# Sums of the query squares in the second layer by block transposition, and exponentials that give their sums

**Profile.** One profiled execution on the slowest core, in us unless ns is written; L12 is line 12 of the kernel. 1 busy time (PEld: TensorE's weight loads), 2 busy tenths in 40 slices (PEclk: granted clock), 3 DMA queues, 4 the chain that ended last, 5 costly groups with the idle time before them and its releaser, 6 DMA issues.

```text
span 1406.6 us, 25980 instructions
## 1 busy us (share of the span) xinstructions
PE 1323.4 (94%) x7400; PEld 1125.6 (80%) x7400; DVE 1050.8 (75%) x2627; ACT 820.9 (58%) x2186; POOL 828.5 (59%) x1028
## 2 busy tenths in 40 slices
PE   6899999999999999999999989899999999999965
PEld 5778888888888888888888777677888888888852
DVE  7676777777767777777677766679777877777898
ACT  3455555555555555555555553476677777777741
POOL 6475474574564664664754454357767667667543
PEclk9999999999999999999999998799999999999976
DMA  4010010010010110110110010111111112111001
GB/s 129 9 61 16 1 61 16 22 38 15 28 39 7 37 30 7 37 30 7 38 37 15 24 44 11 38 45 44 55 45 52 46 36 67 45 35 55 8 1 60
DMA packets 27878, 49.01 MB, mean 35 GB/s; under 512 B 4145, under 2 KB 4401, under 8 KB 27826
## 3 DMA queue, kind: packets, MB, share of 16 engines
q1 hardware_dynamic: 27826, 48.38, 10.9%
HBM read 46.27 MB, written 2.10 MB: 34 GB/s over the span
## 4 chain that ended last, share of the span: by engine, by line
PE 68%; DVE 17%; issue 6%; ACT 5%; POOL 4%; DMA 0%; DVEq 0%; SPq 0%; ACTq 0%; POOLq 0%
PE q_bank L305 9%; PE q_bank L307 8%; PE q_bank L306 8%; PE d_bank L305 5%; PE d_bank L307 5%; PE d_bank L306 5%; PE o_bank L305 3%; PE s_bank L1112 3%; PE o_bank L307 3%; PE o_bank L306 3%; PE t_bank L569 3%; DVE nmx L831 2%; PE s_bank L305 2%; PE s_bank L306 2%; PE s_bank L307 2%
## 5 line engine op out<-in xcount | busy, mean ns | idle before, releaser
L509 POOL TENSOR_TENSOR probs<-probs,rs 128x512 f32<-128x512 f32 x128 | 133.6, 1044 | 297.6 <-DVE rs L844 297.6
L729 ACT ACTIVATE probs<-s_bank,nb,rq 128x320 f32<-128x320 f32 x256 | 156.6, 617 | 171.9 <-DVE nb L835 171.9
L305 PE MATMUL q_bank<-xT_lo,wq_hi 128*128 128x512 f32 x480 | 194.9, 406 | 7.1 <-DVE vc_lo L951 5.3
L307 PE MATMUL q_bank<-xT_hi,wq_hi 128*128 128x512 f32 x480 | 188.4, 393 | 0.0
L306 PE MATMUL q_bank<-xT_hi,wq_lo 128*128 128x512 f32 x480 | 187.6, 391 | 0.0
L321 POOL TENSOR_TENSOR rq<-rq_var,mhalf 128x8 f32<-128x8 f32 x64 | 106.0, 1657 | 91.9 <-DVE rq_var L389 76.3
L889 DVE TENSOR_TENSOR qT_lo<-q_bank,qT_hi 128x512 fp32r<-128x512 f32 x60 | 41.5, 692 | 120.9 <-ACT sq L356 120.9
L305 PEld LDWEIGHTS q_bank<-xT_lo,wq_hi 128*128 128x128 f32 x480 | 90.5, 189 | 31.7 <-DVE vc_lo L951 8.0
L831 DVE TENSOR_REDUCE nmx<-s_bank 128x1 f32<-128x320 f32 x256 | 113.1, 483 | 2.5
L307 PEld LDWEIGHTS q_bank<-xT_hi,wq_hi 128*128 128x128 f32 x480 | 90.4, 188 | 20.5
L306 PEld LDWEIGHTS q_bank<-xT_hi,wq_lo 128*128 128x128 f32 x480 | 90.8, 189 | 17.5
(11 more groups left out here) (372 smaller groups left out, 4301.2 us busy)
## 6 DMA issues: line engine op xcount, KB each, us to landing
raw_a<-in_wq SPq DMA_DIRECT2D x64, 256.0 KB, 2.6
raw_a<-in_wkv SPq DMA_DIRECT2D x32, 256.0 KB, 2.7
raw_o<-in_wo SPq DMA_DIRECT2D x32, 256.0 KB, 2.7
raw_o<-in_wo SPq DMA_DIRECT2D x8, 512.0 KB, 3.8
raw_a<-in_wo SPq DMA_DIRECT2D x8, 512.0 KB, 3.4
xs<-in_x SPq DMA_DIRECT2D x8, 256.0 KB, 4.9
out<-xs SPq DMA_DIRECT2D x8, 256.0 KB, 2.1
fwv<-in_fw SPq DMA_DIRECT2D x4, 256.0 KB, 2.6
```

Of the source, the lines that this page charges most:

```text
L305: pe.matmul(dst, lhs[0], rhs[1], start=start, stop=False)
L307: return pe.matmul(dst, lhs[0], rhs[0], start=False, stop=stop)
L509: pool.tensor_tensor(p2[:, :, 0:256], p2[:, :, 0:256], r2.to_broadcast([P, 2, 256]), ALU.mult)\
L729: act.activation(probs[:, par, j, 0:320], s_bank[j % 2][:, 0:320], ACT.Exp, bias=nb[:, par, j:j + 1], scale=rq[:, head, tile:tile + 1], ac ...
```

**Old kernel.**

| What | Value |
| --- | --- |
| Time, median of 3 | 1403.86 us |
| The profiled execution: its time, its span | 1408.42 us, 1406.6 us |
| TensorE, VectorE, ScalarE, GpSimd busy over the span | 94%, 75%, 58%, 59% |
| The same in the second layer's loop, 1100 to 1150 us, of 50.00 us | 50.00, 39.36, 36.91, 33.55 us |
| Granted TensorE clock in that stretch | 1.00 |
| Chain that ended last, over the span | TensorE 68%, VectorE 17% |
| GpSimd adding the squares, 128x512 (L349), one | 1293 ns |
| GpSimd scaling the probabilities, 128x256 (L1047), one | 615 ns |
| Idle of VectorE before `qT_lo` (L1384), 1100 to 1200 us, 15 of them | 15.5 us, released by ScalarE's squares |

**Computes.**

```python
q = (hidden_states @ Wq.T).reshape(bsz, q_len, H, HD).transpose(0, 2, 1, 3)   # H = 32, HD = 128
...
q = _rmsnorm(q, q_norm_w)       # needs mean(q*q) over the 128 of a head
k = jnp.repeat(k, GROUPS, axis=1)
v = jnp.repeat(v, GROUPS, axis=1)
k = _rmsnorm(k, k_norm_w)
scores = jnp.einsum('bhqd,bhkd->bhqk', q, k) * scale
scores = scores + attention_mask[:, :, :, :kv_len]
probs = jax.nn.softmax(scores.astype(jnp.float32), axis=-1).astype(q.dtype)
out = jnp.einsum('bhqk,bhkd->bhqd', probs, v)
...
return out @ Wo.T
```

**Patch.** In the second layer the squares of a slot are now one activation of 128x512 into `sq[:, 0, :]` in place of two of 64x512. VectorE transposes them in 32 by 32 blocks into `sq[:, 1, :]`, GpSimd adds each run of 32 down to 8 in two steps, and VectorE adds the 8 in the next slot, behind `vw_lo`. TensorE sums the partial sums of two slots with one matmul against `same_lane` in place of eight against `pair_ones`; the variance is then four instructions on 32 partitions in place of one. GpSimd's addition of the two halves of the squares goes. The four exponentials of a slot write their sums to `sm`, and VectorE's sum over `pn1` goes.

```diff
         def turned(L):
 
-            return L.l == 0
+            return True
+
+        def query_turned(dve, L, g, s):
+
+            k = g * SLOTS + s + 4
+            if exists(k, UNITS):
+                dve.wait_ge(L.sq_done, k + 1)
+                wait(dve, L.sq_sum, k)
+                dve.transpose(sq[:, 1, :], sq[:, 0, :]).then_inc(L.sq_turned, 1)
+
+        def query_halved_pool(pool, L, g, s):
+
+            k = g * SLOTS + s + 4
+            if exists(k, UNITS):
+                rows = sq[:, 1, :].rearrange("p (b k) -> p b k", k=QUAD)
+                pool.wait_ge(L.sq_turned, k + 1)
+                pool.tensor_tensor(rows[:, :, 0:16], rows[:, :, 0:16], rows[:, :, 16:32], ALU.add).then_inc(L.sq_half, 1)
+                pool.wait_ge(L.sq_half, k * 2 + 1)
+                pool.tensor_tensor(rows[:, :, 0:8], rows[:, :, 0:8], rows[:, :, 8:16], ALU.add).then_inc(L.sq_half, 1)
+
+        def query_reduced(dve, L, g, s):
+
+            k, pos = g * SLOTS + s + 4, s % 2
+            if exists(k, UNITS):
+                dve.wait_ge(L.sq_half, (k + 1) * 2)
+                wait(dve, L.ssq_mm, query_pair(g, s))
+                dve.tensor_reduce(part_sum[:, pos, :], sq[:, 1, :].rearrange("p (b k) -> p b k", k=QUAD)[:, :, 0:8],
+                                  AX.X, ALU.add).then_inc(L.sq_sum, 1)
...
-                query_fold_pool(pool, L, g, s)
                 query_norm_pool(pool, L, g, s - 1)
                 if exists(u, UNITS):
                     pool.wait_ge(L.rs_ready, u + 1)
                     pool.tensor_tensor(pn1[:, par, :, :], pn1[:, par, :, :],
                                        rs[:, par, :].unsqueeze(2).to_broadcast([P, 4, CTX]), ALU.mult)\
                         .then_inc(L.pn_ready, 1)
+                query_halved_pool(pool, L, g, s)
...
                     for j in range(4):
-                        ins = act.activation(pn1[:, par, j, :], sc1[:, par, j, :], ACT.Exp, bias=nmx[:, par, j:j + 1])
+                        ins = act.activation(pn1[:, par, j, :], sc1[:, par, j, :], ACT.Exp, bias=nmx[:, par, j:j + 1],
+                                             accum_out=sm[:, par, j:j + 1])
                     ins.then_inc(L.exp_done, 1)
...
                     for rows, (hi, lo) in vw_parts(vw, s):
                         ins = dve.tensor_tensor(lo, o_bank[0][rows, :], hi.bitcast(F32), ALU.subtract)
                     ins.then_inc(L.vw_lo, 1)
+                query_reduced(dve, L, *before(g, s))
                 if exists(k, UNITS):
                     head, half = s % 4, (s // 4 + 1) % 2
                     dve.wait_ge(L.sq_done, k + 1)
                     hi, lo = [x[:, head, half * 512:half * 512 + 512] for x in qT]
                     dve.tensor_tensor(lo, query_bank(g, s)[:, :], hi.bitcast(F32), ALU.subtract).then_inc(L.q_lo, 1)
+                query_turned(dve, L, g, s)
                 if s % 2 == 0 and exists(query_pair(g, s - 1), PAIRS_Q):
                     query_var(dve, L, g, s - 1, t_bank[0][:, 256:256 + sum_columns(L)])
                 if exists(u, UNITS):
                     dve.wait_ge(L.exp_done, u + 1)
-                    dve.tensor_reduce(sm[:, par, :], pn1[:, par, :, :], AX.X, ALU.add).then_inc(L.dve_step, 1)
-                    dve.wait_ge(L.dve_step, u * 3 + 3)
                     wait(dve, L.pn_ready, u - 1)
                     dve.reciprocal(rs[:, par, :], sm[:, par, :]).then_inc(L.rs_ready, 1)
```

More of the change, by code:

```diff
@@ L218, in __init__ @@
                 self.q_lo = s("q_lo")
-                self.sq_turned = s("sq_turned") if l == 0 else None
+                self.sq_turned = s("sq_turned")
+                self.sq_half = s("sq_half") if l == 1 else None
                 self.sq_sum = s("sq_sum")
@@ L1349, in slot @@
                     dve.tensor_tensor(raw[:, :, 0, :], raw[:, :, 0, :], x4, ALU.add).then_inc(L.dve_step, 1)
-                    dve.wait_ge(L.dve_step, u * 3 + 1)
+                    dve.wait_ge(L.dve_step, u * 2 + 1)
                     for j in range(4):
@@ L1356, in slot @@
                     ins.then_inc(L.dve_step, 1)
-                    dve.wait_ge(L.dve_step, u * 3 + 2)
+                    dve.wait_ge(L.dve_step, u * 2 + 2)
                     dve.tensor_reduce(nmx[:, par, :], x4, AX.X, ALU.max, negate=True).then_inc(L.nb_ready, 1)
```

**Outcome.** New time over old: 1.0342, so slower.

The changed kernel takes 1452.86 us, the median of 4 runs (1444.82 to 1455.24), where the kernel before takes 1403.38 (4 runs). The ratio is 1.0342, with a 95% interval of 1.0298 to 1.0386: slower by 49.5 us. An execution more than 1.5% above the fastest of its kernel counts as slow, and the ratios are taken without it.

What follows compares the result with a forecast made beforehand. TensorE, 50.00 us busy in 50, was taken to limit the second layer's loop. Each pair gains 0.65 us and loses 2.1 to 2.3, about 1.45 net, 43 us over some 30 pairs: 1446 us, range 1422 to 1466.

Steps and rivals of the forecast that it cites:

- The bound: Second layer's loop: TensorE is the limit, 50.00 us busy in 50, so the change pays only through TensorE.
- The cause: Even slots: TensorE's sum matmul must wait for the previous slot's partial sums, which VectorE makes behind `vw_lo` of the even slot.
- The saving: TensorE's sums of squares: one matmul of about 0.15 us replaces eight taking 0.81 us, 0.65 us less for each pair.
- TensorE's wait for the partial sums: Even slot, before the sum matmul: TensorE arrives at 1145.84, partial sums stand at about 1148.2; 2.1 to 2.3 us lost per pair.
- these cancel: `vw_lo` ends about where it did: Chain from odd slot's query copy to `vw_lo`: time saved and time added on ScalarE and VectorE balance, leaving its end unchanged.
- The prediction's own terms: Chain up to `vw_lo`: squares save 0.6 us, dropped sum 0.42; transposition adds 0.71, four accumulator reads 0.194 us each.
- The accumulator reads: ScalarE's exponentials: four added reads of 0.194 us each come ahead of the reciprocal.
- the transposition: VectorE's transposing of the squares adds 0.71 us behind `qT_lo`, in the chain to `vw_lo`.
- The reduction of the partial sums: VectorE behind `vw_lo`: takes 0.42 us, like the reduction of `sm`, so partial sums stand at about 1148.2.
- GpSimd's two halvings: GpSimd's adding down of the squares: about 1.0 us, ended before VectorE asks for them.
- some 30 pairs: Steady loop of the second layer: each pair of slots loses about 1.45 us net, 43 us in all, three per cent.
- a slightly lower granted clock: TensorE: its idle gaps may also lower its granted clock a little; no size given.

**Why the prediction was right.**

**The bound.** The prediction had TensorE as the limit of the second layer's loop, with 50.00 us busy in 50. That held: removing VectorE's sum over the probabilities alone left the loop's group of eight slots at 55.2 us and the kernel at 1401.9 us against 1403.8.

**The cause.** It said that TensorE would wait in every even slot for partial sums which VectorE makes behind `vw_lo` of that same slot. This is the main cause of the measured 49.5 us, and it was shown by moving that one reduction ahead of `vw_lo`, with all the new work kept: the kernel fell from 1452.9 to 1414.4 us, which is 38.5 of the 49.5, and the loop's group from 58.6 to 53.8, below the 55.2 of before. The loop then took less than before, so what remains of the loss lies outside it; its cause in this kernel was not tried. With the new squares alone and the exponentials as before the kernel took 1454.0 us.

**The saving.** Eight small matmuls replaced by one were put at 0.65 us for a pair. Measured from the start of the sums to the next transposes it is 0.81 less 0.24, so 0.57 us; the one matmul appears as two records. With the wait nearly gone, the loop did gain: 1.4 us in a group of four pairs, 0.35 in each, as TensorE was still idle for 0.2 us in each.

**The wait was overestimated.** TensorE's wait for the partial sums was put at 2.1 to 2.3 us; it was idle for 1.3 us in a pair (9.1 us in seven). The step that failed is "these cancel: `vw_lo` ends about where it did". Counted from the odd slot's query copy, `vw_lo` began 6.40 us later in the kernel before (1140.01 to 1146.41) and 5.63 us later in the kernel after (1162.56 to 1168.19), so 0.77 us sooner. The prediction's own terms do not cancel either: 0.6 and 0.42 us saved against 0.71 and 0.78 added would make it 0.47 us later.

Two terms were mis-sized. The accumulator reads were counted in full, 4 times 0.194 us, but each overlaps the next exponential: the four exponentials with their reads held the chain for 1.43 us, against 1.07 us for the four without, so they add 0.36 us. And the transposition adds nothing ahead of the reciprocal, because VectorE does it while ScalarE runs those exponentials: it ended at 1164.99, where the reciprocal began. These are the lines of the kernel before that this is read against:

```profile
1141.85 1.07 ACT L1295 ACTIVATE pn<-sc,nmx 128x64 f32<-128x64 f32 x4
...
1143.40 0.18 DVE L1392 RECIPROCAL rs<-sm 128x4 f32<-128x4 f32 x1
...
1145.61 0.39 PE L307 MATMUL q_bank<-xT_hi,wq_hi 128*128 128x512 f32 x1
```

So the reciprocal began 2.43 us behind the query copy (1162.56 to 1164.99), not 3.39 (1140.01 to 1143.40). The reduction of the partial sums itself takes 0.29 us, not 0.42, as it reads half the elements. GpSimd's two halvings took 1.20 us, not 1.0, and still ended 2.5 us before VectorE asked for them.

A pair in the loop therefore lost 0.85 us net (58.6 less 55.2, by four), not 1.45, and the loop's 40 slots gave 17.2 us. The idle time and the saving give nearly this. Before, the sums started 0.23 us behind the start of the last projection matmul (1145.61 to 1145.84), after 1.85 us behind it (1168.18 to 1170.03). That is a delay of 1.62 us where the profile shows 1.46 of idle time, so 0.16 goes on top of the 1.3, and 1.46 less 0.57 is 0.89.

**The edges were left out.** The prediction took all of some 30 pairs as alike. In the written-out slots at the layer's start and end VectorE also rounds the last product's weights; the partial sums come later still, TensorE waits up to 5.2 us, and parts run at a lower granted clock. The first eight slots lost 10.1 us, units 48 to 56 lost 8.3, and the seven steps from unit 56 to 63 lost 4.0. With the rounding cut down in both kernels the first two fell to 4.4 and 4.2 us and the whole difference from 49.5 to 35.0 us. So this overlap costs some 14 us by the medians, and 9.8 by these two stretches of one execution each. The last 4 us did not change with it (4.2), and their cause was not tried.

**The total.** 1446 us was forecast and 1452.9 measured. At 1.45 us each, the 20 pairs of the loop were put at 29 us and gave 17.2; the other 10 were put at 14.5 us, and the slots outside the loop gave 22.4 (10.1, 8.3 and 4.0). These make 39.6 us. Of the other 9.9, 4.1 lie ahead of and behind these slots in the profiled executions, and 5.8 are the distance of these two executions from the medians. So the cause was right, its size for a pair in the loop was 1.7 times too large, and that the total came out close is luck: the edges, which were left out, made up for it.

**The clock.** The prediction allowed for a slightly lower granted clock. In the loop it stayed at 1.00, the 2.4 GHz level, despite a wait of 1.3 us in each pair. It fell in stretches with longer waits, though not behind each of them: over the first eight slots, with a wait of 5.2 us, it was 0.90 where it was 0.97 before. In the kernel before with one wait added ahead of the sums, of up to 2.0 us, it was 0.90 over 100 us of the loop and 0.58 in the 5 us in which one such wait of 1.89 us ended, so partly at the level of 1.2 GHz. The Trainium skill, TensorE: Matmul & The Clock Gate, section "What's actually happening", says that a gate passes pulses of the 2.4 GHz clock according to how busy the engine has been recently; the trace agrees, with the fall behind idle times.

**What to carry to other kernels.**

Moving work off the limiting engine pays only if what it then waits for stands early enough in the other engine's fixed order: here one reduction behind 1.4 us of other work turned a gain of 1.4 us a group into a loss of 3.4, and moving one line gave 38 us back. The busy share did not tell the two apart, for VectorE was busy for 86% of the time in the slow form and for 91% in the fast one. Count the slots at a loop's ends by themselves when they carry extra work on the engine that now feeds the bottleneck.

**What the hardware showed that was not expected.**

A VectorE instruction took three times as long beside GpSimd. In the kernel before, one `TENSOR_SCALAR` over 128x512 in the rounding took 1.33 us when it ran beside GpSimd's subtraction for `wo_lo`, and the next, with GpSimd idle, took 0.43 us. This is its timeline:

```profile
975.33 1.29 POOL L1053 TENSOR_TENSOR wo_lo<-raw_o,wo_hi 128x512 fp32r<-128x512 f32 x1
975.57 1.33 DVE L1797 TENSOR_SCALAR fwv<-fwv 128x512 f32<-128x512 f32 x1
976.94 0.43 DVE L1798 TENSOR_SCALAR fwa<-fwv 128x512 uint32<-128x512 uint32 x1
977.40 0.43 DVE L1800 TENSOR_SCALAR fwa<-fwa 128x512 f32<-128x512 f32 x1
```

It is not the line: L1797 took 0.41 and 0.42 us at the layer's end, with GpSimd idle. In the kernel after it is another of these instructions, L1829, that meets GpSimd: it took 1.40 and 1.39 us beside `wo_lo`, and 0.43 twice with GpSimd idle. Of the 24 instructions of this kind in the two kernels, the 12 that met none of GpSimd's took 0.41 to 0.43 us, and the 12 that met one took 0.50 to 1.40. Not every VectorE instruction is slower there: the two of `vw_lo` in the kernel after took 1.39 us when `wo_lo` ran beside them for 0.6 us (`vw_lo` from 1161.13, `wo_lo` until 1161.72), and 1.38 to 1.39 us otherwise. The Trainium skill, GPSIMD Engine Reference, section "1. Specifications", lists the memory interfaces of GpSimd as shared with VectorE and names instructions in a two-port mode among those that contend; the trace agrees that there is contention, with 1.33 and 1.39 us against 0.43, and does not show the mode that these instructions ran in.

GpSimd's halving of the squares, 128x256 in runs of 16, took 738 ns, where its product over 128x256 for the probabilities took 613 ns in the same stretch. Why was not tried.
